# A gated cross-attention and expert layer on one core: the loop over batch pairs written out on every engine

**Profile.** How to read it: one execution, slowest core, us unless ns; L and a number is a source line. 1 busy time by engine, 2 the same in 40 slices (tenths; PEclk the granted TensorE clock), 3 DMA queues, 4 the chain that set the end, 5 groups by cost and what they waited for, 6 DMA issues and landing times. The chain is left out here.

```text
span 1506.5 us, 30216 instructions
## 1 busy us (share of the span) xinstructions
PE 1433.3 (95%) x8320; PEld 1194.0 (79%) x8320; DVE 1093.6 (73%) x3085; ACT 888.2 (59%) x2536; POOL 764.2 (51%) x915
## 2 busy tenths in 40 slices
PE   5899999999999999999999999999999999999998
PEld 4688887878788887887878878787888878878886
DVE  5667767777777677767778777777776777677763
ACT  6546656656566556566556566565566566666552
POOL 3335455445455445555545555444655554554454
PEclk8689999999999999999999999999999999999999
DMA  4000000000000000000000000000000000000000
GB/s 142 19 1 33 33 31 10 32 26 32 33 15 25 33 25 33 32 10 30 25 33 32 33 7 32 26 32 33 32 7 33 25 33 32 22 18 32 8 16 27
DMA packets 29021, 42.76 MB, mean 28 GB/s; under 512 B 4672, under 2 KB 12288, under 8 KB 28928
## 3 DMA queue, kind: packets, MB, share of 16 engines
q1 hardware_dynamic: 28928, 41.90, 8.1%
HBM read 25.11 MB, written 16.78 MB: 28 GB/s over the span
## 5 line engine op out<-in xcount | busy, mean ns | idle before, releaser
L305 PE MATMUL bkM<-we,x2T 128*128 128x512 f32 x3072 | 789.8, 399 | 1.1 <-DVE acc_v L933 1.1
L305 PEld LDWEIGHTS bkM<-we,x2T 128*128 128x128 f32 x3072 | 556.0, 189 | 110.6 <-DVE acc_v L933 1.8
L606 ACT ACTIVATE a_out<-bkM,gate 128x256 f32<-128x256 f32 x512 | 215.2, 475 | 187.4 <-PE bkM L305 185.1
L450 POOL TENSOR_TENSOR a_sum<-a_sum,a_out 128x256 f32<-128x256 f32 x256 | 188.4, 736 | 131.4 <-ACT a_out L606 112.7
L933 DVE SCALAR_TENSOR_TENSOR acc_v<-bkM,gate,acc_v 128x256 f32<-128x256 f32 x384 | 185.6, 483 | 36.8 <-PE bkM L305 27.0
L406 POOL TENSOR_TENSOR rstd<-ve,minus_half 128x4 f32<-128x4 f32 x64 | 64.8, 1012 | 256.6 <-DVE ve L740 256.6
L406 POOL TENSOR_TENSOR q_r<-q_ve,minus_half 128x16 f32<-128x16 f32 x32 | 93.2, 2911 | 135.0 <-DVE q_ve L816 135.0
L517 ACT ACTIVATE xn<-x_sb,shift,rstd 128x256 f32<-128x256 f32 x128 | 66.5, 590 | 111.8 <-DVE shift L749 111.8
L437 POOL TENSOR_TENSOR probs<-probs,p_inv 128x308 f32<-128x308 f32 x128 | 90.3, 716 | 79.1 <-DVE p_inv L831 79.1
L406 POOL TENSOR_TENSOR k_r<-k_ve,minus_half 77x8 f32<-77x8 f32 x32 | 52.3, 1633 | 122.1 <-DVE k_ve L789 122.1
L455 POOL TENSOR_TENSOR y<-a_sum,acc_v 128x256 f32<-128x256 f32 x128 | 94.0, 735 | 10.9
(11 more groups left out here) (162 smaller groups left out, 2799.1 us busy)
## 6 DMA issues: line engine op xcount, KB each, us to landing
x_sb<-in_x SPq DMA_DIRECT2D x32, 512.0 KB, 3.6
out<-y SPq DMA_DIRECT2D x64, 256.0 KB, 2.0
ctx_sb<-in_ctx SPq DMA_DIRECT2D x32, 154.0 KB
stage<-in_L_ffn_We SPq DMA_DIRECT2D x2, 1024.0 KB, 8.0
stage<-in_L_xattn_Wkv SPq DMA_DIRECT2D x1, 512.0 KB, 5.9
stage<-in_L_xattn_Wq SPq DMA_DIRECT2D x1, 256.0 KB, 6.2
stage<-in_L_xattn_Wfc SPq DMA_DIRECT2D x1, 256.0 KB, 4.1
bias_bc<-in_L_xattn_fc_b SPq DMA_DIRECT2D x1, 128.0 KB, 5.3
```

The source lines that it names most:

```text
L305: mm = nc.tensor.matmul(out, l, r, start=(i == 0), stop=(i == len(terms) - 1))
L450: nc.gpsimd.tensor_tensor(a, o[:, 0] if i == 1 else a, o[:, i], ALU.add).then_inc(a_summed.sem, 1)
L606: ins = nc.scalar.activation(a_out[:, t % 2, (e // 4) * 2 + i], bkM[1][:, i * D:(i + 1) * D], ACT.Copy, scale=gate[:, m.parity, t, e:e + 1])
```

**Timings so far.**

| what | value |
|---|---|
| time, median of 3 | 1496.6 us |
| span of the profiled execution | 1506.5 us, 30216 instructions |
| TensorE matmuls busy | 1433.3 us (95%), 8320 |
| VectorE busy | 1093.6 us (73%) |
| ScalarE busy | 888.2 us (59%) |
| GpSimd busy | 764.2 us (51%) |
| granted TensorE clock, mean of the span | 0.983 |
| instruction queues | 81 packets with 0.66 MB and 12 with 0.20 MB |
| TensorE waits before `attend` on VectorE's `pT` | 31.0 us in 32 places, longest 1.0 |
| TensorE waits before `x_transpose` on ScalarE's `xn1` | 10.5 us in 14 places, longest 1.1 |

**Computes.**

```python
def reference(x, ctx, g_xattn, g_ffn, Wq, Wkv, Wfc, fc_b, qn_w, kn_w, Wr, We):
    h = layernorm(x)                                # (64, 256, 256)
    q = rms_norm((h @ Wq) per head of 64, qn_w)     # 4 heads
    k, v = split(ctx @ Wkv); k = rms_norm(k, kn_w)  # ctx (64, 77, 256)
    a = softmax(q k^T / 8) v                        # per head
    x = x + tanh(g_xattn) * (a @ Wfc + fc_b)
    h = layernorm(x)
    logits = h @ Wr.T                               # 8 experts
    w = softmax(top-2 logits); keep a token of an expert while its rank < capacity 97
    x = x + tanh(g_ffn) * sum over the 2 kept experts of w_e * (h @ We[e])
    return x
```

**Change tried.**

`pipeline` runs over n = 0 to 31 in Python and emits all 32 steps one behind the other on each engine. No engine has a loop left, and `Pair(0, n)` makes every index and every wait value a constant. The steps themselves, their order and their waits are the same.

```diff
-        LOOPS = (PAIRS - 4) // 2
-
...
         def pipeline(engine, fill, step):
 
+            def pair(n):
+                return Pair(0, n) if n < PAIRS else None
+
             fill()
-            step(Pair(0, 0), Pair(0, 1), Pair(0, 2), Pair(0, 3))
-            with engine.Fori(0, LOOPS) as j:
-                step(Pair(j, 1), Pair(j, 2), Pair(j, 3), Pair(j, 4))
-                step(Pair(j, 2), Pair(j, 3), Pair(j, 4), Pair(j, 5))
-            step(Pair(LOOPS, 1), Pair(LOOPS, 2), Pair(LOOPS, 3), None)
-            step(Pair(LOOPS, 2), Pair(LOOPS, 3), None, None)
-            step(Pair(LOOPS, 3), None, None, None)
+            for n in range(PAIRS):
+                step(pair(n), pair(n + 1), pair(n + 2), pair(n + 3))
```

**Forecast.** TensorE was taken to bound the kernel, with its waiting to be won: 18.6 us for turns and 14.6 us for wait values, 1496.6 less 33.2 or 1463.4 us, forecast as 1465 us because some may come back, between 1457 and 1481 us.

**Outcome.** The kernel now needs 1.3% less time.

The changed kernel takes 1476.65 us (median of 4, 1476.46 to 1477.31), the kernel before in the same comparison 1496.27 us (1494.82 to 1496.76): 19.6 us less, ratio 0.987 with a 95% interval of 0.9856 to 0.9884. The forecast was 1465 us, in a range of 1457 to 1481 us.

What follows compares the result with a forecast made beforehand.

Steps and rivals of the forecast that it cites:

- That TensorE bounds the kernel and that its waits are what can be won: TensorE: matmuls busy for 95% of the span, none taken away by the change; only TensorE's waiting can be won.
- The turn: Loop's turn: VectorE stands still 2.31 us, TensorE waits 0.86 us for normalised x; 14 times 1.33 us, or 18.6 us.
- The second term: Ahead of the first pT product: register wait values make VectorE's chain late; 28 loop steps times 0.52 us, or 14.6 us.
- The first term: Loop's turn on VectorE: without it the longer step becomes as short as the other; 14 times 1.33 us, or 18.6 us.
- Fetching: TensorE's or VectorE's sequencers run dry about 2 us in each of 28 steps: 56 us lost, 1520 us; slower 0.08.

**Why the prediction was right in direction and 12 us too low.**

The main cause of the measured 19.6 us is the turn of VectorE's loop. With the loop left on VectorE alone the kernel took 1493.5 us, 16 us above the written-out one (1476.65 and 1477.82 us, in two comparisons on other chips), and its 13 long steps, one for each turn, make up 15.5 us. With VectorE alone written out and the other four engines looped, an undisturbed execution had no long step and took 1473.0 us. Where, by their times, no execution was disturbed by the second effect below, looped less written-out was 14.4 us (1491.82 and 1477.42, with one operation replaced in both) and 13.1 us (1490.96 and 1477.82).

**That TensorE bounds the kernel and that its waits are what can be won: right.** Its 8320 matmuls stay, 1433.3 us busy before and 1420.9 us after. The waits before the transposes of the normalised x fell from 10.5 us in 14 places to 1.2 us in 2.

**The turn, put at 14 times 1.33 us or 18.6 us: the mechanism was right, the size a little high.** A loop of 14 rounds turns 13 times. The 13 long steps of the profile before exceed the others by 16.6 us in all (sum of the 13, less 13 times 44.91 us), 1.27 us each; in the looped kernel with one operation replaced they exceed them by 16.9 us. Part of it comes back: a written-out step takes 44.38 to 44.48 us, a free looped one 44.32 to 44.36 us, and some 0.08 us in 29 steps are 2.3 us. 16.9 less 2.3 is 14.6 us, beside the 14.4 us measured for that pair of kernels.

**The second term, 28 times 0.52 us or 14.6 us for wait values from registers: this is the step that failed.** The 0.5 us a step were real in the profile but had another cause. GpSimd adds up `a_sum` in SBUF while VectorE adds two masks in SBUF, `both`. Where GpSimd's second addition goes first, `both` takes 0.78 us instead of 0.19 us and the products with `pT` start 0.5 us later. I call that held, and 0.19 us free; in the held profiles it repeats in all 28 steps of the loop. With the loop kept on the four engines besides VectorE, and no register value on VectorE, one program took 1473.0 and 1473.3 us in two executions and 1489.5 and 1491.3 us in two others; its profiles, one on each of two chips, show `both` at 0.192 us and steps of 44.3 us, or 0.779 us and steps of 44.9 us. With `both` made by a one-input reduction the same program took 1474.2 to 1476.3 us in all four. And with a loop body of 14 steps, which keeps all register values, a step took 44.3 us. What the loop does to this is done by GpSimd: its additions start 22.62 to 22.65 us after the q product (the product with `wq`, by which the steps are measured) from its loop and 22.68 to 22.72 us in written-out code, and `both` was held in just the loop's steps. So writing out did remove the 0.5 us, but only from those executions that had it, and through GpSimd's start and not VectorE's wait values.

On this the Trainium skill, page "SBUF — State Buffer", section "Who interferes with whom", says that a VectorE instruction with two SBUF inputs contends with a GpSimd instruction that reads SBUF, that the port pair which the two engines share is an exclusive lock, that the order of issue decides which of them is blocked, and that a `tensor_reduce` never contends on trn2. The traces agree: 0.78 us ending with GpSimd's addition, 0.19 us when free, and 0.22 us for the reduction beside it.

**Why the profile misled.** The profile of the kernel before was a held execution, with a span of 1506.5 us, while the runs that gave its time took 1494.8 to 1496.8 us. The sum took 0.52 us a step off a time that did not hold it in full. Its own numbers gave the warning: with a span 10 us above the median time, the profiled execution was not a typical one, and a term as large as that gap needs a second look. Had the runs been made where the kernel before had a median of 1504.4 us, the gain would have been about 27 us (an estimate: less 1476.65 to 1477.82 us, measured on other chips); where it took 1489.5 to 1492.5 us it was 13.1 us. That step 0, which is written out, was 0.52 us shorter was read as an effect of constants on VectorE; the same step has GpSimd written out too, and that was the difference that counted.

**That the time fell within the stated range is in part luck.** The first term alone gives 1496.6 less 18.6, or 1478.0 us, 1.4 us from the measured time; the second took the forecast 12 us past it, and the width of the range, up to 1481 us, covered that.

**Fetching, given 0.08 to make the kernel slower: no cost of note.** The instruction queues moved 1.70 MB instead of 0.86 MB, and the profiled steps of the written-out kernel, from step 0 on, lie within 0.1 us of each other. The 0.06 to 0.1 us a step by which they exceed free looped ones may have to do with it. They are not VectorE's: with VectorE alone looped the short steps took 44.37 to 44.47 us, with VectorE alone written out 44.32 to 44.39 us; no run isolates which other engine it is. For VectorE the weighing was even the wrong way round, for its loop fetched more than its written-out code: one of the two queues moved 0.94 MB in 115 packets with VectorE alone looped, 0.62 MB in 76 with nothing looped, 0.66 MB in 81 with all looped, and 0.34 MB in 42 with all but VectorE looped.

**What stays open.** Which of the executions of the first comparison were held, and for how many of their steps, isn't known, as they left no trace: 1494.8 to 1496.8 us lies between 1490 to 1492 us (free: the looped kernel with the reduction, traced, took 1489.6 us) and 1502 to 1509 us (held, by the traced span of 1506.5 us). So 13 to 14.4 of the 19.6 us are shown to be turns, and the other 5 to 6.5 us are not attributed by a trace; a hold in some of the steps would fit. GpSimd's loop alone was enough to bring the hold on (1474.2, 1475.3, 1489.3 and 1490.2 us), but why its additions start 0.06 us earlier from the loop, and what tips an execution to one side, isn't shown. The written-out kernel was free in its two profiles but for one step and the last (0.69 and 0.60 us), and none of its 9 executions exceeded 1478.7 us; that it can't be held isn't proved.

**What to carry to other kernels.**

A loop's turn costs what the latest engine loses at it, so look for "issue" stops that come once per round on an engine off the bottleneck and follow them to the bottleneck's wait; write out the loop, or lengthen the body, if they arrive there, and count turns as rounds less one. It need not be written out everywhere: with VectorE alone written out and `both` made by the reduction, all four executions took 1474.2 to 1476.3 us, no more than with all five engines written out (1475.2 to 1478.7 us, on other chips). When the profiled execution's span and the timed median differ by more than the usual couple of us, the profile shows another condition of the kernel: take no term from it that has the size of the gap. A small VectorE operation whose recorded duration jumps by a factor of four and ends with a GpSimd operation is held by it, as `both` was here, and one with a single input avoided it.

**What the runs showed of the hardware that I had not expected.**

- The same program runs in two conditions, 14 to 19 us apart over some 1480 us: in each step of the loop a 0.19 us VectorE addition and a 0.74 us GpSimd addition start within 0.01 us of each other, and one holds up the other. In the three held profiles VectorE's was the one held up in all 28 steps, by 0.59 us; in the two free ones that had GpSimd looped, GpSimd's was, by 0.06 us.
- The same additions on GpSimd start 0.06 us earlier in a step when they come from a loop than when they are written out, in every profile.
- TensorE's turn was free with two steps in the body (with VectorE written out and TensorE looped, a free execution had all steps at 44.32 to 44.39 us). With 14 steps in it TensorE stopped for 2.77 us on "issue" at the one turn, and the step was 5.7 us longer. The instruction queue that I take for TensorE's, as it grew when TensorE's code did, moved 0.20 MB in 12 packets with the short body and 1.18 MB in 72 with the long one. The Trainium skill, page "Runtime: NRT & Kernel Launch", section "Instruction fetch mechanics", gives TensorE 128 KiB for instructions and most other engines 32 KiB, and says that a taken branch to a target outside the current window has to wait for a fetch. The traces agree for TensorE. VectorE's 31 us in 13 stops with the short body go with more fetching as well (0.66 MB against 0.34 MB on the other queue, with VectorE looped and written out), but no run here varies its body alone, so that its body is outside the window at a turn isn't shown.
